# PSUM as tensors of two banks: one maximum and one pt_lo per tile on VectorE, pt_hi cut at four blocks

**Profiler page.** One profiled execution on the slowest core, in us unless ns is written; L12 is line 12 of the kernel. 1 busy time (PEld: TensorE's weight loads), 2 busy tenths in 40 slices (PEclk: granted clock), 3 DMA queues, 4 the chain that ended last, 5 costly groups with the idle time before them and its releaser, 6 DMA issues.

```text
span 167.0 us, 3705 instructions
## 1 busy us (share of the span) xinstructions
PE 141.1 (85%) x1044; PEld 112.5 (67%) x1044; DVE 141.1 (85%) x392; ACT 129.4 (77%) x403; POOL 85.6 (51%) x123
## 2 busy tenths in 40 slices
PE   5995969979999999579978994489899999999651
PEld 5984849949999999479867862256555665555530
DVE  0459999988899889987999999987999999999921
ACT  3068598598999999677897966837999999999730
POOL 6050543937788999999684716421342222332220
PEclk9999999999999999999999999959999999999999
DMA  4999997000000000000000000000101011010111
GB/s 125 330 386 386 370 365 270 2 4 0 0 0 2 4 0 0 2 0 0 0 2 4 0 0 0 0 2 0 63 4 63 11 52 63 0 63 0 65 63 63
DMA packets 8334, 11.53 MB, mean 69 GB/s; under 512 B 577, under 2 KB 6914, under 8 KB 8322
## 3 DMA queue, kind: packets, MB, share of 16 engines
q1 hardware_dynamic: 8114, 11.28, 19.8%
q10 hardware_dynamic: 208, 0.12, 0.3%
HBM read 9.29 MB, written 2.10 MB: 68 GB/s over the span
## 4 chain that ended last, share of the span: by engine, by line
PE 26%; DVE 25%; ACT 19%; POOL 17%; issue 10%; ACTq 1%; POOLq 0%; DVEq 0%
ACT g_relu L455 8%; PE bank L858 7%; PE bank L886 6%; ACT hq_t L467 6%; POOL probs L294 4%; PE bank L828 3%; DVE h_amax L731 3%; POOL xt_lo L311 3%; POOL w_sb L331 3%; ACT xq_t L474 3%; DVE neg_max L549 2%; PE bank L906 2%; DVE h_sb L726 2%; PE bank L984 2%; PE bank L871 2%
## 5 line engine op out<-in xcount | busy, mean ns | idle before, releaser
L403 ACT ACTIVATE expd<-bank,exp_bias,rstd 128x77 f32<-128x77 f32 x128 | 51.2, 435 | 2.1 <-DVE exp_bias L559 2.1
L964 PE MATMUL bank<-w_q,xq_t 128*128 128x512 bf16 x128 | 33.7, 388 | 7.6 <-DVE h_sb L726 7.4
L340 POOL TENSOR_SCALAR h_rounded<-h_sb,h_mul 128x1024 f32<-128x1024 f32 x16 | 18.0, 1126 | 40.4 <-DVE h_mul L744 40.4
L403 ACT ACTIVATION_READ_ACCUMULATOR expd<-bank,exp_bias,rstd 128x1 f32 x128 | 28.8, 225 | 0.0
L455 ACT ACTIVATE g_relu<-bank 128x512 f32<-128x512 f32 x32 | 19.0, 593 | 7.1 <-PE bank L964 7.0
L964 PEld LDWEIGHTS bank<-w_q,xq_t 128*128 128x128 bf16 x128 | 10.4, 98 | 20.5 <-DVE h_sb L726 8.6
L294 POOL TENSOR_TENSOR probs<-expd,inv_sum 128x512 f32<-128x512 f32 x16 | 16.8, 1052 | 13.1 <-DVE inv_sum L564 11.6
L726 DVE TENSOR_TENSOR h_sb<-bank,g_sq 128x512 f32<-128x512 f32 x32 | 21.9, 685 | 1.3 <-ACT g_sq L461 1.3
L886 PE MATMUL bank<-bw_hi,pt_hi 128*128 128x256 f32 x80 | 20.4, 290 | 2.9 <-DVE x_sb L584 1.8
L461 ACT ACTIVATE g_sq<-g_relu 128x512 f32<-128x512 f32 x32 | 20.2, 631 | 1.0
L392 ACT ACTIVATE pt_hi<-bank 128x384 fp32r<-128x384 f32 (+1 forms) x32 | 12.2, 435 | 10.6 <-PE bank L871 10.4
(11 more groups left out here) (96 smaller groups left out, 306.4 us busy)
## 6 DMA issues: line engine op xcount, KB each, us to landing
xt_sb<-x_t SPq DMA_DIRECT2D x4, 512.0 KB, 10.2
x_sb<-x SPq DMA_DIRECT2D x8, 256.0 KB, 9.4
out<-x_sb SPq DMA_DIRECT2D x16, 128.0 KB, 1.9
w_sb<-wg_t SPq DMA_DIRECT2D x1, 1024.0 KB, 9.0
w_sb<-wu_t SPq DMA_DIRECT2D x1, 1024.0 KB, 12.1
w_sb<-wd_t SPq DMA_DIRECT2D x1, 1024.0 KB, 14.4
wq_sb<-wq_t SPq DMA_DIRECT2D x1, 512.0 KB, 5.4
wo_sb<-wo SPq DMA_DIRECT2D x1, 512.0 KB
```

What stands on the lines that cost most here:

```text
L340: pool.tensor_scalar(h_rounded[:, u, :], h_sb[:, u, :], h_mul[:, u:u + 1], MAGIC, ALU.mult, ALU.add).then_inc(hr_done, 1)
L403: last = act.activation(expd[:, u, h * CTX:(h + 1) * CTX], ps[:, col:col + CTX], ACT.Exp, bias=exp_bias[:, u, h:h + 1], scale=rstd[:, bass ...
L964: last = pe.matmul(bank[2 * f + m][:, :], xq_t[:, u, k, :], w_q[:, 2 * m + k, f * HF:(f + 1) * HF], start=(k == 0), stop=(k == KD - 1))
```

**Timings so far.**

| | us |
|---|---|
| median of 3 runs | 170.72 (169.14 to 170.84) |
| the profiled execution's own time | 168.9 |
| span of the profile | 167.0 |
| VectorE (DVE) busy | 141.1 (85%) |
| TensorE matmuls (PE) busy | 141.1 (85%) |
| ScalarE (ACT) busy | 129.4 (77%) |
| GpSimd (POOL) busy | 85.6 (51%) |

**Task.**

```python
x = x + xattn(layernorm(x), ctx)       # 8 heads of 64: softmax(q k^T / 8) v, then Wo and bo
x = x + ffn(layernorm(x))
# xattn: q = x Wq, k = ctx Wk, v = ctx Wv
# ffn:   g = bitlinear(x, w_gate); u = bitlinear(x, w_up); h = relu(g)**2 * u; bitlinear(h, w_down)
# bitlinear: act_quant(x) (8 bits, a scale per row) @ weight_quant(w).T (-1, 0, 1, one scale)
```

**Change tried.** The eight one-bank PSUM tensors become four of two banks, and `bank[n]` is a half of one. The maxima of both banks are taken by one instruction over a view of both halves. The five transposed blocks lie one behind the other across banks 4 and 5, four in the first and one in the second; `pt_hi` is still two copies, of four blocks and one; `pt_lo` is one instruction and waits for both copies. The counts of `pt_lo_done` follow.

```diff
-        bank = [stack.enter_context(nc.psum_tensor(f"bank{n}", [P, 512], F32)) for n in range(8)]
-        pt_ps = (bank[4][:, 0:3 * P], bank[5][:, 0:2 * P])
-        PT_CUT = (slice(0, 3), slice(3, PT))
+        twin = [stack.enter_context(nc.psum_tensor(f"twin{n}", [P, 1024], F32)) for n in range(4)]
+        bank = [twin[n // 2][:, (n % 2) * 512:(n % 2 + 1) * 512] for n in range(8)]
+        pt_ps = twin[2][:, 0:PT * P].rearrange("p (k q) -> p k q", q=P)
+        PT_CUT = (slice(0, 4), slice(4, PT))
...
             def split_pt(t):                                     # ScalarE
                 for n in range(2):
                     act.wait_ge(pt_done, 2 * t + n + 1)
-                    act.activation(pt_hi[:, PT_CUT[n], :], pt_ps[n].rearrange("p (k q) -> p k q", q=P),
-                                   ACT.Copy).then_inc(pt_hi_done, 1)
+                    act.activation(pt_hi[:, PT_CUT[n], :], pt_ps[:, PT_CUT[n], :], ACT.Copy).then_inc(pt_hi_done, 1)
...
-                for n in range(2):                               # VectorE, score_max
-                    last = dve.tensor_reduce(neg_max[:, u, n * H // 2:(n + 1) * H // 2],
-                                             bank[2 * u + n][:, 0:HALF].rearrange("p (h j) -> p h j", j=CTX),
-                                             AX_X, ALU.max, negate=True)
-                last.then_inc(max_done, 1)
+                both = twin[u][:, :].rearrange("p (s c) -> p s c", s=2)[:, :, 0:HALF]
+                dve.tensor_reduce(neg_max[:, u, :].rearrange("p (s h) -> p s h", s=2),
+                                  both.rearrange("p s (h j) -> p s h j", j=CTX),
+                                  AX_X, ALU.max, negate=True).then_inc(max_done, 1)
...
             def split_pt(t):                                     # VectorE
-                for n in range(2):
-                    dve.wait_ge(pt_hi_done, 2 * t + n + 1)
-                    dve.tensor_tensor(pt_lo[:, PT_CUT[n], :], pt_ps[n].rearrange("p (k q) -> p k q", q=P),
-                                      pt_hi[:, PT_CUT[n], :].bitcast(F32), ALU.subtract).then_inc(pt_lo_done, 1)
+                dve.wait_ge(pt_hi_done, 2 * t + 2)
+                dve.tensor_tensor(pt_lo[:, :, :], pt_ps, pt_hi[:, :, :].bitcast(F32),
+                                  ALU.subtract).then_inc(pt_lo_done, 1)
...
                 if after(t, 1):                                  # TensorE, transpose_p
-                    pe.wait_ge(pt_lo_done, 2 * t)
+                    pe.wait_ge(pt_lo_done, t)
                 for n in range(2):
                     for k in range(PT_CUT[n].start, PT_CUT[n].stop):
-                        q = (k - PT_CUT[n].start) * P
-                        last = pe.transpose(pt_ps[n][:, q:q + P], probs[:, u, k * P:(k + 1) * P], ident[:, :])
+                        last = pe.transpose(pt_ps[:, k, :], probs[:, u, k * P:(k + 1) * P], ident[:, :])
                     last.then_inc(pt_done, 1)
```

More of the change, by code:

```diff
@@ L882, in attend @@
                     if left is pt_lo:
-                        pe.wait_ge(pt_lo_done, 2 * t + 2)
+                        pe.wait_ge(pt_lo_done, t + 1)
                     for k in range(PT):
@@ L1021, in _ @@
             gate_up(1, 1, 1)
-            pe.wait_ge(pt_lo_done, 2 * TILES)
+            pe.wait_ge(pt_lo_done, TILES)
             ff_step(0, 0)
```

**Outcome.** Run time went up by 0.63%.

The changed kernel takes 169.70 us (median of 20 runs, 169.05 to 171.22) and the kernel before, run as often beside it, 169.14 us: ratio 1.0063, 95% interval 1.0041 to 1.0084. That is slower, and the interval lies clear of 1, where a gain of a tenth of a per cent had been forecast. The ratio overstates it, as executions over a microsecond longer, at a lower mean clock of TensorE, were left out of it for the kernel before and not for the changed one: at a mean clock of 0.99 the medians are 169.13 us (18 of 35 runs, made beside the first four experiments) and 169.56 us (13 of 20), 0.25% apart. The profiled executions agree with that: 168.9 and 169.38 us, spans of 167.0 and 167.4 us.

The account below looks back on a forecast made before the run. Bound in the attention tiles by TensorE, then GpSimd, then VectorE; -0.35 us from merging and +0.25 us at the last tile give -0.1 us on 170.72. Predicted 170.5 us, between 169.2 and 171.5 us.

Parts of the forecast that it names:

- its sum: Whole kernel: -0.35 us saved ahead of the last tile, +0.25 us lost there, -0.1 us on 170.72.
- one instruction saves its fixed part: VectorE's merged pt_lo and maxima: about 0.82 and 0.79 us each, some 0.05 us saved for each pair.
- the savings of 0.35 us ahead of the last tile: Chain before the last tile: five maxima and two pt_lo merged, together about 0.35 us less.
- the last tile loses about 0.25 us through the wait for both copies: Last tile: pt_lo starts about 0.3 us later, after both copies, and ends about 0.25 us later.
- the later first copy falls into ScalarE's idle time: All tiles: the first copy on ScalarE comes 0.1 us a tile later, absorbed by ScalarE's idle time before it.
- pt_lo's wait costs only at the last tile: All tiles: waiting for both copies costs nothing where VectorE arrives late; at the last tile VectorE does wait.

Follow-up runs that it names:

- the first four experiments: Kernel before with pt_lo waiting for both copies, 1.0041; changed kernel with pt put back, 1.0023, two pt_lo at cut of four, 1.0063, last tile in old form, 1.0059.

**Why the prediction was wrong.**

It forecast a gain of 0.1 to 0.2 us (its sum gives 0.1, its figure of 170.5 us 0.2); the time rose by 0.63%, interval 0.41 to 0.84%, about 0.4 us in the traces. The time of 169.70 us lies in the range of 169.2 to 171.5 us by luck, since the kernel before itself measured 169.14 us and not 170.72; the direction was missed.

The main cause: in the last tile the merged pt_lo ends later, and the time saved ahead of it does not arrive to pay for that. From the start of that tile's transposes on TensorE to the end of pt_lo the kernel before took 1.94 us, the changed one 2.25. The tile itself began 0.05 us late, counted in both traces from the maxima ahead of all changed pt work, where it was to begin 0.35 us early. That makes 0.36 us at the end of pt_lo, and as much at the last coefficients of the feed-forward part.

The runs bear this out. With the kernel before and one wait changed, so that the first pt_lo of every tile waits for both copies, the last coefficients came 0.56 us late and the time rose to 1.0041 of before (interval 1.0003 to 1.0079); with that wait in the last tile alone they came 0.26 us late. With the last tile alone of the changed kernel put back to three and two blocks and two pt_lo, that tile took 1.94 us again, and the last coefficients came 0.24 us earlier. With all pt work put back and the rest of the change kept they came 0.03 us earlier than in the kernel before.

Point by point:

- That one instruction saves its fixed part: right. One pt_lo took 0.82 us against 0.87 to 0.89 for two, one maximum 0.78 against 0.84. (The pairs of maxima in the chain of waits took 0.76 to 0.88 us, not up to 0.86 as the prediction read.) The Trainium skill, "Perfetto Trace Analysis", section "Optimizing Scalar/DVE Operations", puts the data-access overhead of a VectorE instruction on PSUM at about 125 ns, and says that grouping can help where the engine is saturated. Here the saving was 60 to 70 ns a pair, and the measurement decides.
- That the savings of 0.35 us ahead of the last tile reach it: the step that failed. At 65 us the changed kernel was 0.10 us ahead, at the scores that TensorE begins at 75 us 0.15 us behind, and at the last tile 0.05 us behind. With only the maxima merged and all pt work put back it was the same: 0.12 us ahead, 0.07 behind, and 0.03 ahead at the last tile. In between GpSimd sets the pace, and its instructions from the normalising of `probs` to `xt_lo` took 0.2 us longer in both, as they met VectorE's `w_q` in another order. From 87 us on (91 us before) the chain runs through TensorE and ScalarE, where a shorter VectorE does not help either.
- That the last tile loses about 0.25 us through the wait for both copies: the mechanism was right. pt_lo began 0.28 us later after the first copy and took 0.07 us less, so 0.21 us.
- That the later first copy falls into ScalarE's idle time: wrong, a term put at nothing. In the last tile the copy began 0.10 us later, as it needs a fourth transpose, and pt_lo with it. With the copies still cut at four and one, but pt_lo in two instructions again, that tile lost 0.22 us by this alone, and the last coefficients were 0.60 us late.
- That pt_lo's wait costs only at the last tile: not so in each trace. At tile 4 the merged pt_lo waited 0.34 us, and the weight scales, for which GpSimd was waiting, came 0.13 us late. The wait in tile 4 alone, put into the kernel before, made them 0.23 us late, and 14 us further on the delay was still 0.26 us. In the changed kernel it was made up by then, so it is not shown to be a part of the loss at the end.

So the sum of the changed kernel reads 0.05 (ahead of the last tile) + 0.10 (the copy begins later) + 0.28 (the wait) - 0.07 (one instruction) = 0.36 us, in place of -0.35 + 0.25.

The Trainium skill states in "Perfetto Trace Analysis", section "Optimizing Scalar/DVE Operations": "If Scalar/Vector aren't saturated, but are causing bubbles on other engines, breaking up instructions may allow work to be completed sooner." Read the other way round, merging may cause such bubbles, and the trace agrees: GpSimd's idle time before the first weight chunk rose from 0.36 to 0.57 us. Breaking up pt_lo alone did not remove it: with two pt_lo at the cut of four blocks it was 0.57 us still, with all of pt put back 0.38.

The losses of merging and of cutting do not add up: in the last tile the wait for both copies alone cost 0.28 us, the cut at four alone 0.22, both with the merge 0.31. Ahead of the last tile either alone lost more (0.27 and 0.38 us) than both together (0.05), and why stays open. A merged pt_lo with the copies still cut at three was not tried.

**What to carry to other kernels.**

Two instructions that follow a producer's two halves are an overlap; merging them buys one fixed part (0.06 us here) and pays the producer's second half (0.3 us) wherever the consumer arrives early. So price a merge from the places in the chain where the consumer would wait for the last half, and search every tile for them, also where the old trace shows no wait at all. Cut such work so that the first piece is ready early; the larger first piece alone lost nearly as much in the last tile (0.22 us) as the wait for both (0.28). And count a saving on one engine only up to the next stretch in which another engine sets the pace: 0.10 us gained here were gone 10 us later.

**What the runs showed of the hardware.**

A few hundredths of a microsecond decide which of two engines is held up. In the stretch where GpSimd sets the pace, its second piece of `probs` and VectorE's `w_q` begin almost together; before, then after:

```profile
72.55 0.36 POOL L297 TENSOR_TENSOR probs<-expd,inv_sum 128x104 f32<-128x104 f32 x1
72.57 0.89 DVE L612 TENSOR_SCALAR w_q<-w_sb 128x1024 bf16<-128x1024 f32 x1
```

```profile
72.47 0.68 DVE L610 TENSOR_SCALAR w_q<-w_sb 128x1024 bf16<-128x1024 f32 x1
...
72.50 0.89 POOL L298 TENSOR_TENSOR probs<-expd,inv_sum 128x104 f32<-128x104 f32 x1
```

The one that begins first takes 0.36 or 0.68 us, the other 0.89. It is so, within 0.01 us, in all seven traces that can be compared here: GpSimd begins first in the kernel before and in the one that waits in tile 15 alone, VectorE in the five others.

TensorE stands idle for 2.29 us up to 109.60 us in the changed kernel, and when it resumes its granted clock is at 0.50 (1.2 GHz) until 112 to 113 us. When the clock falls and rises differs between executions: with the last tile alone put back TensorE resumes at 109.58 us, after the same idle time, but both the fall and the rise come about 0.4 us later. The windows of the changed kernel, then of that one (us, then busy time of PE, PEld, DVE, ACT and POOL, clock, DMA share, GB/s):

```profile
112.00:113.00 1.00, 1.00 (x11) 0.83 (x9) 0.27 (x2) 0.97 (x3) 0.99 (x1) 0.73 0.00 0
```

```profile
112.00:113.00 1.00, 1.00 (x9) 0.76 (x7) 0.27 (x2) 0.97 (x3) 1.00 (x1) 0.53 0.00 0
```

With the clock at 0.53 and not 0.73 in that microsecond, the eight matmuls of the down projection there took 1.45 us against 1.24, which is nearly the 0.24 us that the kernel had just gained. An effect of this size has to be read from the trace ahead of such a drop, not from the total time.
